# Four graph attention layers on one core: the third layer's destination row as transposes with permuted output, and orders of their own for the first and last iterations

## The chip, the core and the metric

The program runs on one core of one Trainium2 chip. The metric is the device time of one execution in microseconds. Six workers of the core appear in the texts: TensorE (PE; PEld is its weight load), ScalarE (ACT), VectorE (DVE), GpSimd (POOL), SyncE (SP, which here issues every DMA) and the DMA engines. Each engine works through its own instructions in program order and meets the others at semaphores.

## The reference

For 16 graphs of 512 nodes with 256 features and one shared adjacency matrix, four layers follow one another, each ending in `x = layernorm(x + layer(x))`.

```python
x = _layernorm(x + L0(x))   # one head, h = x W (128 wide), e = self + neighbour, leaky_relu 0.2, softmax over
                            # neighbours, output [attention @ h, h]
x = _layernorm(x + L1(x))   # 8 heads of 32: q, k, v with biases, masked softmax(q k^T / sqrt(32)) v, then Wo
x = _layernorm(x + L2(x))   # one head, Wh = x W, e = src_i + dst_j, leaky 0.2, masked softmax, @ Wh
x = _layernorm(x + L3(x))
# L3, for h in 4 heads (256 wide), then once more with W_out over the 1024 joined features:
#   Wh = x W_h;  e[i, j] = f1[i] + f2[j];  e = where(e > 0, e, 0.01 e);  e = where(adj > 0, e, -1e9)
#   out_h = elu(softmax_j(e) @ Wh)
# then y = relu(out w1 + b1) w2 + b2 + out, and a layernorm with gamma and beta
```

All arithmetic is in float32.

## The kernel before

A graph's work is cut into five parts, and 19 iterations (t = -2 to 16) run them as a pipeline: part a (layer 0) of graph t + 2, part f (layers 1 and 2) of graph t + 1, part b (the four heads of layer 3) of graph t, and parts c (layer 3's output head) and e (the feed-forward part, the last two layernorms and the store) of graph t - 1. So iteration -2 has part a alone, -1 has a and f, 0 has a, f and b, 1 to 13 have all five, 14 has no a, 15 has neither a nor f, and 16 has only c and e.

A part is a fixed list of stages, and on each engine it is a generator that yields after each step. What sets the order in which parts share an engine is `TURNS`: for each engine a string such as "9f 2b 5f 2b 3f 4b 1e", read as nine steps of part f, two of b, and so on; a part without steps left is skipped. The same strings serve every iteration. Within a part the order never changes.

Names that the prediction uses:

- A stage "wh" multiplies the nodes by the weights (L496; for part c L506, over the joined heads `ht`); the result has two more columns, the source and destination terms f1 and f2.
- "fbc" makes the destination row: f2 as one row over all 512 nodes in every partition, in one PSUM bank. For parts a, f and c it is four transposes of a broadcast column (`turn`, L436). For part b it is L472: four matmuls with the broadcast column as weights and `ident_cs`, an identity with permuted columns, as the moving operand. ScalarE then adds f1 and takes the leaky slope for four tiles of nodes (L717), VectorE adds the mask and takes the maxima (L915), ScalarE the exponentials (L725).
- For part b and for layer 1 the probabilities are then turned by VectorE in blocks of 32 x 32 (L933, "turn" and "round"), and DMAs on SyncE's queue move the blocks to their places (L387, four per half, from Sb to ptb for part b, from Sf to ptf for part f). That is why part b's row has its columns in the order (c, s) rather than (s, c): 512 columns stand as c of 4, j of 4 tiles, s of 32.
- L576 are layer 1's scores, eight rounds of four; L592 its attention ("hattn"), L560 part b's attention ("attn"), L990 the product with the spread reciprocals ("zbc", L436 from RZb), then ELU (L757, L760 on ScalarE, L960 on VectorE).
- GpSimd makes the -0.5 powers of the layernorms (L878), adds part a's nodes to x, adds BETA (L861) and spreads reciprocals for part f (L871).
- PSUM is three rings of banks, "s" (4), "x" (2) and "b" (2). A stage that fills a bank waits until the bank's last reader is done.

## Time and profile before

| what | us |
|---|---|
| median of 3 runs | 2624.13 |
| the three runs | 2625.95, 2624.13, 2607.86 |
| the profiled execution | 2615.55 |
| its span, first to last instruction | 2613.7 |
| TensorE busy | 2289.8 |
| VectorE busy | 1796.1 |
| ScalarE busy | 1536.1 |
| GpSimd busy | 259.6 |

The busy times are of one profiled execution and overlap one another. The mean granted TensorE clock was 0.956 of full speed. Float32 matmuls appear in the trace as two records each (two passes), transposes as one; "x8" in a row of L472 is therefore four matmuls. "issue" as a releaser means that the profile shows nothing that the engine waited for.

### The profile page before, as it was taken

To read this page: it belongs to the slowest core of one execution; us is meant where nothing else is said; L and a number is where in the kernel's file an instruction comes from. 1 tells how busy PE (TensorE), PEld (TensorE's weight loads), DVE (VectorE), ACT (ScalarE), POOL (GpSimd) and SP (SyncE) were. 2 spreads that over 40 slices of the span, in tenths; PEclk is the share of its full clock that TensorE was granted. 3 is DMA by queue.
4 is the path that set the end of the run, shared out by engine and by line. 5 is a ranking of instruction groups with operands and counts; after the bars stand their busy time and mean duration, and the time that the engine had idled before them with its cause. 6 is when DMAs were issued, how large, how long until landed. Compare 5 with 4: busy or idle time off the path is not lost. (4 is left out here: it accounts for less than half of the span.)

```text
span 2613.7 us, 34564 instructions
## 1 busy us (share of the span) xinstructions
PE 2289.8 (88%) x10892; PEld 1501.9 (57%) x10892; DVE 1796.1 (69%) x4497; ACT 1536.1 (59%) x3461; POOL 259.6 (10%) x184
## 2 busy tenths in 40 slices
PE   7568989899898989999898989989899998978875
PEld 5244656556475656657565665747566574745634
DVE  3548587776868777686877777686776768676342
ACT  2427476674748566574847657484765748465432
POOL 0000101001010100111010100101010010101000
PEclk7679999999999999999999999999999999989898
DMA  5406153342616244251615334161433416143020
GB/s 160 112 24 146 41 122 72 92 107 57 143 40 142 53 111 100 65 129 33 158 45 120 82 80 114 38 157 49 113 81 81 114 44 150 41 113 81 25 49 16
DMA packets 231764, 228.68 MB, mean 87 GB/s; under 512 B 26272, under 2 KB 226208, under 8 KB 231200
## 3 DMA queue, kind: packets, MB, share of 16 engines
q1 hardware_dynamic: 231584, 226.48, 36.2%
q8 instruction: 89, 1.46, 0.2%
q14 instruction: 91, 0.75, 0.1%
HBM read 16.66 MB, written 8.39 MB: 10 GB/s over the span
## 5 line engine op out<-in xcount | busy, mean ns | idle before, releaser
L560 PE MATMUL b_ring<-ptb,whb 128*128 128x512 f32 x1024 | 476.1, 612 | 70.8 <-issue 51.6
L736 ACT ACTIVATE Zf<-Zf,GQ 128x512 f32<-128x512 f32 x512 | 364.8, 714 | 133.9 <-DVE GQ L923 133.9
L933 DVE STREAM_TRANSPOSE Sf<-Zf 128x512 f32<-128x512 f32 x512 | 336.4, 690 | 90.1 <-DMA ptf<-Sf 83.6
L560 PEld LDWEIGHTS b_ring<-ptb,whb 128*128 128x128 f32 x1024 | 190.7, 195 | 298.5 <-issue 298.5
L923 DVE CUSTOM_DVE_ANT_1 Zf<-s_ring,mask 128x512 f32<-128x512 f32 x512 | 322.6, 681 | 57.5 <-PE s_ring L576 57.4
L496 PE MATMUL b_ring<-W,xtb 128*128 128x258 f32 x1024 | 278.4, 407 | 69.3 <-ACT Zb L717 39.5
L496 PEld LDWEIGHTS b_ring<-W,xtb 128*128 128x128 f32 x1024 | 187.5, 197 | 180.5 <-ACT Zb L717 46.0
L725 ACT ACTIVATE Zb<-Zb,Gb 128x512 f32<-128x512 f32 x320 | 229.4, 722 | 53.1 <-DVE Gb L915 52.7
L702 ACT ACTIVATE whb<-b_ring 128x258 f32<-128x258 f32 x320 | 117.7, 379 | 231.8 <-PE b_ring L506 184.5
L717 ACT ACTIVATE Zb<-b_ring,whb 128x512 f32<-128x512 f32 x320 | 199.7, 688 | 56.2 <-issue 24.1
L506 PE MATMUL b_ring<-W,ht 128*128 128x258 f32 x1024 | 228.1, 380 | 3.8 <-DVE pre L990 3.8
L915 DVE CUSTOM_DVE_ANT_1 Zb<-Zb,mask 128x512 f32<-128x512 f32 x256 | 171.8, 696 | 69.1 <-ACT Zb L717 69.1
L506 PEld LDWEIGHTS b_ring<-W,ht 128*128 128x128 f32 x1024 | 192.7, 189 | 33.0 <-DVE pre L990 4.6
L757 ACT ACTIVATE ex<-pre 128x1024 f32<-128x1024 f32 x80 | 84.5, 1056 | 181.1 <-DVE pre L990 181.0
L576 PE MATMUL s_ring<-qkt 32*128 32x512 f32 x1024 | 157.9, 687 | 32.3 <-DVE GQ L923 30.7
L933 DVE STREAM_TRANSPOSE Sb<-Zb 128x512 f32<-128x512 f32 x256 | 165.0, 682 | 4.1 <-ACT Zb L725 4.0
L871 POOL COPY rzx<-rzs 128x512 f32<-128x512 f32 x32 | 29.6, 926 | 1297.2 <-DVE rzs L948 1297.2
L592 PE MATMUL x_ring<-ptf,whf 128*32 128x512 f32 x1024 | 128.0, 644 | 9.0 <-issue 8.9
L990 DVE TENSOR_TENSOR pre<-b_ring,rzbb 128x512 f32<-128x512 f32 x128 | 85.3, 685 | 54.8 <-PE b_ring L560 54.8
L960 DVE SCALAR_TENSOR_TENSOR ht<-ex,pre 128x1024 f32<-128x1024 f32 x64 | 77.3, 1208 | 63.7 <-ACT ex L760 63.7
L915 DVE CUSTOM_DVE_ANT_0 Zf<-Zf,mask 128x512 f32<-128x512 f32 x128 | 113.1, 906 | 7.5 <-ACT Zf L717 7.5
L545 PE MATMUL b_ring<-whb,ptb 128*128 128x256 f32 x512 | 116.2, 385 | 0.0
(125 smaller groups left out, 3689.1 us busy)
## 6 DMA issues: line engine op xcount, KB each, us to landing
ptf<-Sf SPq DMA_DIRECT2D x1024, 128.0 KB, 2.7
ptb<-Sb SPq DMA_DIRECT2D x512, 128.0 KB, 2.7
x_in<-x_dram SPq DMA_DIRECT2D x16, 512.0 KB, 3.5
out_dram<-ob SPq DMA_DIRECT2D x16, 512.0 KB, 2.6
W<-w_dram SPq DMA_DIRECT2D x2, 1024.0 KB, 11.8
Zb<-adj_dram SPq DMA_DIRECT2D x1, 1024.0 KB, 6.3
ht<-w3t_dram SPq DMA_DIRECT2D x1, 1024.0 KB, 7.2
ht<-w4t_dram SPq DMA_DIRECT2D x1, 1024.0 KB, 9.7
```

The source lines that it names most:

```text
L496: last = pe.matmul(job.bank[:, t % per * n:(t % per + 1) * n], src[:, k, t * P:(t + 1) * P], wt, start=k == 0, stop=k == K - 1)
L506: last = pe.matmul(jobs["c", b, "wh", H3, t].bank[:, 0:D + 2], ht[:, k, t * P:(t + 1) * P], W4[:, k, :], start=k == 0, stop=k == H3 * K - 1)
L560: last = pe.matmul(job.bank[:, :], whb[:, h % 2, j, k * P:(k + 1) * P], ptb[:, :, :, j, :].rearrange("p a t r -> p t a r"), start=j == 0, ...
L576: pe.matmul(job.bank[:, :], qkt[rows, 0, m, t * P:(t + 1) * P], qkt[rows, 1, m, :], start=True, stop=True).then_inc(job.full, 1)
L592: last = pe.matmul(job.bank[DH * g:DH * (g + 1), :], whf[:, j, DH * h:DH * (h + 1)], ptf[:, :, :, g, j, :], start=j == 0, stop=j == T - 1)
L702: act.activation(dst, src, ACT.Copy).then_inc(job.drained, 1)
L717: act.activation(z[:, t, :], job.bank[:, :], ACT.Prelu, bias=whs[:, t, n:n + 1], alpha=slope(part)).then_inc(done, 1)
L725: act.activation(z[:, t, :], z[:, t, :], ACT.Exp, bias=G[part][:, which(part, h), t:t + 1], scale=-1.0, accum_out=ZS[part][:, which(part, ...
L736: act.activation(z, z, ACT.Exp, bias=GQ[:, q % 2, g:g + 1], scale=-1.0, accum_out=zs1[:, t, HG * m + g:HG * m + g + 1]).then_inc(probs["f" ...
L915: dve.tensor_tensor_reduce(zt, zt, masked, -1.0, 3e38, ALU.add, ALU.min, G[part][:, which(part, h), t:t + 1]).then_inc(maxed[part].sem, 1)
L923: dve.tensor_tensor_reduce(by_c(Z["f"][:, g, :]), by_c(job.bank[:, :]), in_order(mask[:, t, :]), -SCALE, 3e38, ALU.add, ALU.min, GQ[:, q % ...
L933: dve.transpose(S[part][:, half, :, tile].rearrange("p c j r -> p c (j r)"), by_c(Z[part][:, t])).then_inc(turned(part, n, t)[0], 1)
```

## The change

It has three parts. Part b's "fbc" becomes four transposes with the plain identity, whose output is written with the columns permuted: element (s, c) of a tile goes to column (c, j, s) of the bank, so that neighbours of the transpose's output lie 128 columns apart. `ident_cs` and the GpSimd copy that made it go. And `TURNS` becomes six tables, chosen by `phase(t)`: "begin" for iterations -2 and -1, "first" for 0, "middle" for 1 to 13, "late", "last" and "end" for 14, 15 and 16. The strings of "middle" differ from the old ones too.

```diff
+PHASES = ("begin", "first", "middle", "late", "last", "end")
 TURNS = {
-    "sp": "9f 2b 5f 2b 3f 4b 1e",
...
-    "pool": "4f 1e 1a 1f 1e 1b 1e 1f",
...
+    "middle": {
+        "sp": "9f 2b 5f 2b 3f 4b 1e",
...
+        "pool": "5f 3e 1f 1a 1b",
...
+    "late": {
+        "sp": "8f 2b 4f 2b 4f 4b 1e 1f",
...
-def turns(engine):
-    return [turn[-1] for turn in TURNS[engine].split() for _ in range(int(turn[:-1]))]
+def phase(t):
+    if t <= 0:
+        return "first" if t == 0 else "begin"
+    return "middle" if t < B - 2 else ("late", "last", "end")[t - B + 2]
+
+
+def turns(engine, t):
+    return [turn[-1] for turn in TURNS[phase(t)][engine].split() for _ in range(int(turn[:-1]))]
...
-            pe.wait_ge(s_id, 4)
+            pe.wait_ge(s_id, 3)
...
                     if part == "b":
-                        last = pe.matmul(job.bank[:, :].rearrange("p (c j s) -> p j c s", c=G4, j=T)[:, t], column,
-                                         ident_cs[:, :], start=True, stop=True)
+                        last = pe.transpose(job.bank[:, :].rearrange("p (c j s) -> p j s c", c=G4, j=T)[:, t], column,
+                                            ident[:, :])
...
-            pool.wait_ge(s_id, 2)
-            pool.tensor_copy(ident_cs[:, :].rearrange("p (c s) -> p c s", c=G4),
-                             ident[:, :].rearrange("p (s c) -> p c s", c=G4)).then_inc(s_id, 1)
-            pool.wait_ge(s_id, 4)
+            pool.wait_ge(s_id, 3)
```

How the tables move instructions is seen at three places. The lines of the changed kernel lie about 75 further down (L387 becomes L464, L436 L513, L472 L549, L496 L573, L545 L622, L576 L653, L592 L669, L631 L708).

SyncE, iteration 14, before (ptf is part f's, ptb part b's):

```order
L387 DMA ptf<-Sf 128x1x256 x36
L387 DMA ptb<-Sb 128x1x256 x8
L387 DMA ptf<-Sf 128x1x256 x20
L387 DMA ptb<-Sb 128x1x256 x8
L387 DMA ptf<-Sf 128x1x256 x8
L387 DMA ptb<-Sb 128x1x256 x16
```

and now:

```order
L464 DMA ptf<-Sf 128x1x256 x32
L464 DMA ptb<-Sb 128x1x256 x8
L464 DMA ptf<-Sf 128x1x256 x16
L464 DMA ptb<-Sb 128x1x256 x8
L464 DMA ptf<-Sf 128x1x256 x16
L464 DMA ptb<-Sb 128x1x256 x16
```

Four transfers of part f that stood ahead of part b's head 0, and eight that stood ahead of head 1, stand behind them. In the iterations before it both kernels have 32, 8, 20, 8, 12, 16.

TensorE, iteration -1, from the last layer 1 attention on, before (Zf with ident are transposes of part a's probabilities first and of part f's last; qkt,ptf is part a's attention, whf,ptf part f's):

```order
L592 MATMUL x_ring<-ptf,whf 32x512 x16
L436 MATMUL x_ring<-ident,Zf 128x128 x4
L631 MATMUL s_ring<-WO,xtf 128x256 x8
L436 MATMUL x_ring<-ident,Zf 128x128 x12
L436 MATMUL x_ring<-ident,xf 128x128 x8
L545 MATMUL s_ring<-qkt,ptf 128x128 x16
L496 MATMUL s_ring<-W,xtf 128x258 x8
L436 MATMUL x_ring<-ident,whf 128x128 x4
L436 MATMUL x_ring<-ident,Zf 128x128 x16
L545 MATMUL s_ring<-whf,ptf 128x256 x16
L436 MATMUL x_ring<-ident,xf 128x128 x8
L436 MATMUL b_ring<-ident,xb 128x128 x4
```

and now, up to iteration 0's first transposes for part f:

```order
L669 MATMUL x_ring<-ptf,whf 32x512 x16
L708 MATMUL s_ring<-WO,xtf 128x256 x8
L513 MATMUL x_ring<-ident,xf 128x128 x8
...
L513 MATMUL x_ring<-ident,whf 128x128 x4
L513 MATMUL x_ring<-ident,Zf 128x128 x4
L622 MATMUL s_ring<-qkt,ptf 128x128 x16
L513 MATMUL x_ring<-ident,Zf 128x128 x16
L622 MATMUL s_ring<-whf,ptf 128x256 x16
L513 MATMUL b_ring<-ident,xb 128x128 x8
L573 MATMUL b_ring<-W,xtb 128x258 x2
L513 MATMUL x_ring<-ident,xf 128x128 x8
```

Part a's transposes and attention go from ahead of part f's weights W to inside and behind them, and part b's transposes and first tile come ahead of part f's next transposes.

TensorE, a steady iteration, from part c's attention to head 0's, before:

```order
L545 MATMUL b_ring<-whb,ptb 128x256 x16
L576 MATMUL s_ring<-qkt 128x512 x4
L496 MATMUL b_ring<-W,xtb 128x258 x8
L472 MATMUL b_ring<-ident_cs,whb 128x4x32 x4
L576 MATMUL s_ring<-qkt 128x512 x4
L496 MATMUL b_ring<-W,xtb 128x258 x4
L576 MATMUL s_ring<-qkt 128x512 x4
L496 MATMUL b_ring<-W,xtb 128x258 x4
```

and now:

```order
L622 MATMUL b_ring<-whb,ptb 128x256 x16
L653 MATMUL s_ring<-qkt 128x512 x4
L573 MATMUL b_ring<-W,xtb 128x258 x8
L549 MATMUL b_ring<-ident,whb 128x32x4 x4
L653 MATMUL s_ring<-qkt 128x512 x4
L573 MATMUL b_ring<-W,xtb 128x258 x2
L653 MATMUL s_ring<-qkt 128x512 x4
L573 MATMUL b_ring<-W,xtb 128x258 x6
```

The scores of the next round go out after one tile of head 1's nodes, not after two.

VectorE, the same place, between the maxima of rounds 3 and 5 (Zf is part f's tile, Zb part b's): before, two maxima L915 on Zb stand ahead of the reciprocals for GpSimd (rzs) and two behind them.

```order
L948 RECIPROCAL rzs<-zs 128x4x4
L915 ISA Zb,Gb<-Zb,mask 128x512
L915 ISA Gb 128x1
L915 ISA Zb,Gb<-Zb,mask 128x512
L915 ISA Gb 128x1
L933 STREAM_TRANSPOSE Sb<-Zb 128x4x128 x2
L933 STREAM_TRANSPOSE Sf<-Zf 128x4x128
L933 STREAM_TRANSPOSE Sb<-Zb 128x4x128 x2
L933 STREAM_TRANSPOSE Sf<-Zf 128x4x128
```

Now all four stand ahead (the last is shown), and the block transposes follow one another:

```order
L989 ISA Zb,Gb<-Zb,mask 128x512
L989 ISA Gb 128x1
L997 ISA Zf,GQ<-s_ring,mask 128x512
L997 ISA GQ 128x1
L1022 RECIPROCAL rzs<-zs 128x4x4
L1007 STREAM_TRANSPOSE Sb<-Zb 128x4x128 x4
L1016 RECIPROCAL RZb<-ZSb 128x4
L1007 STREAM_TRANSPOSE Sf<-Zf 128x4x128 x4
```

Two maxima moved up past the reciprocals, and two of part f's transposes down past part b's.

## Rows read from the trace of the kernel before

**Rows 1.** Busy time by stretch: from:to, length, engines (instructions), clock, DMA share, GB/s.
```profile
core 0: us, PE busy (x) PEld busy (x) DVE busy (x) ACT busy (x) POOL busy (x), PEclk, DMA share, GB/s
...
35.00:168.40 133.40, 77.23 (x344) 45.27 (x344) 67.25 (x176) 44.77 (x110) 8.53 (x7) 0.70 0.29 67
168.40:307.30 138.90, 116.93 (x529) 70.02 (x530) 90.31 (x213) 80.63 (x185) 9.11 (x6) 0.91 0.41 95
307.30:2267.30 1960.00, 1804.31 (x8789) 1186.58 (x8788) 1457.63 (x3649) 1242.03 (x2809) 211.68 (x143) 0.99 0.38 91
...
2267.30:2426.20 158.90, 135.07 (x602) 84.91 (x601) 106.84 (x268) 87.29 (x197) 14.35 (x10) 0.95 0.35 83
2426.20:2551.30 125.10, 91.96 (x334) 61.59 (x332) 50.22 (x122) 52.74 (x109) 8.08 (x5) 0.89 0.16 38
```

**Rows 2.** Groups by form: count, busy us, mean ns of one, idle before.
```profile
L472 PE MATMUL b_ring<-ident_cs,whb 128*128 128x128 f32 x512 | 74.2, 284 | 1.6 <-ACT whb L702 1.0
...
L436 PE MATMUL b_ring<-ident,RZb 128*128 128x128 f32 x256 | 40.2, 281 | 11.7 <-DVE RZb L942 11.7
...
L915 DVE CUSTOM_DVE_ANT_1 Zb<-Zb,mask 128x512 f32<-128x512 f32 x256 | 171.8, 696 | 69.1 <-ACT Zb L717 69.1
...
L861 POOL TENSOR_TENSOR xb<-xb,BETA 128x1024 f32<-128x1024 f32 x16 | 40.8, 2548 | 0.0
```

**Rows 3.** TensorE's waits, steady iterations (307.3 to 2267.3): total us, times, longest.
```profile
PE b_ring L496 <- ACT Zb L717: 32.8, 13, 2.6
PE b_ring L560 <- issue: 30.7, 35, 2.0
PE x_ring L436 <- POOL rzx L871: 23.0, 14, 2.8
PE b_ring L496 <- DVE pre L990: 20.2, 16, 1.9
```

**Rows 4.** TensorE's timeline, steady iteration 8: start, length, records, idle before.
```profile
1410.89 1.14 PE L496 MATMUL b_ring<-W,xtb 128*128 128x258 f32 x4 [2.55 <-ACT Zb L717]
...
1426.68 3.67 PE L560 MATMUL b_ring<-ptb,whb 128*128 128x512 f32 x8 [1.37 <-issue]
...
1437.48 1.14 PE L576 MATMUL s_ring<-qkt 32*128 32x512 f32 x8 [0.16 <-DVE GQ L923]
...
1447.07 0.60 PE L436 MATMUL b_ring<-ident,RZb 128*128 128x128 f32 x4
1447.51 1.06 PE L472 MATMUL b_ring<-ident_cs,whb 128*128 128x128 f32 x8
1448.40 0.60 PE L436 MATMUL x_ring<-ident,qkt 128*128 128x128 f32 x4
1449.42 7.11 PE L560 MATMUL b_ring<-ptb,whb 128*128 128x512 f32 x16 [0.42 <-DMA ptb<-Sb]
```

**Rows 5.** SyncE's queue, iteration 14: start, length, issues.
```profile
2304.47 28.94 SPq L387 DMA_DIRECT2D ptf<-Sf  x31
2333.50 6.46 SPq L387 DMA_DIRECT2D ptb<-Sb  x8
```

**Rows 6.** TensorE's timeline, iteration 14, heads 0 and 1 of part b.
```profile
2342.21 6.57 PE L560 MATMUL b_ring<-ptb,whb 128*128 128x512 f32 x8 [8.17 <-issue]
...
2368.62 8.75 PE L560 MATMUL b_ring<-ptb,whb 128*128 128x512 f32 x16 [3.61 <-DMA ptb<-Sb]
```

**Rows 7.** TensorE's timeline, iterations -1 and 0.
```profile
134.71 4.46 PE L545 MATMUL s_ring<-qkt,ptf 128*128 128x128 f32 x32
139.00 3.65 PE L496 MATMUL s_ring<-W,xtf 128*128 128x258 f32 x16
...
146.76 1.97 PE L436 MATMUL x_ring<-ident,Zf 128*128 128x128 f32 x8 [3.27 <-ACT Zf L725]
...
168.44 2.21 PE L436 MATMUL x_ring<-ident,xf 128*128 128x128 f32 x8 [9.15 <-DVE xf L1029]
...
290.17 5.18 PE L560 MATMUL b_ring<-ptb,whb 128*128 128x512 f32 x8 [3.08 <-issue]
```

**Rows 8.** TensorE's timeline, the start of iteration 16.
```profile
2551.28 14.19 PE L506 MATMUL b_ring<-W,ht 128*128 128x258 f32 x64 [3.78 <-DVE pre L990]
```

More of the change, by code:

```diff
@@ L72 @@
 ITERATIONS = range(-2, B + 1)
+PHASES = ("begin", "first", "middle", "late", "last", "end")
 TURNS = {
[10 rows of a table removed]
-}
-def turns(engine):
-    return [turn[-1] for turn in TURNS[engine].split() for _ in range(int(turn[:-1]))]
+    "begin": {
[13 rows of a table added]
+    },
+    "first": {
[11 rows of a table added]
+    },
+    "middle": {
[10 rows of a table added]
+    },
+    "late": {
[10 rows of a table added]
+    },
+    "last": {
[12 rows of a table added]
+    },
+    "end": {
[13 rows of a table added]
+    },
+}
+def phase(t):
[4 more added lines that the diff above has]
+    return [turn[-1] for turn in TURNS[phase(t)][engine].split() for _ in range(int(turn[:-1]))]
 def take_turns(engine, steps):
@@ L96, in take_turns @@
         parts = {p: steps(p, t + AHEAD[p], STAGES[p]) for p in STAGES if 0 <= t + AHEAD[p] < B}
-        for p in turns(engine):
+        for p in turns(engine, t):
             next(parts.get(p, iter(())), None)
@@ L144, in place_jobs @@
         parts = {p: fillings(p) for p in STAGES if 0 <= t + AHEAD[p] < B}
-        for p in turns("pe"):
+        for p in turns("pe", t):
             for key in next(parts.get(p, iter(())), ()):
@@ L185, in graph_layers @@
         ident = sb("ident", [P, P])
-        ident_cs = sb("ident_cs", [P, P])
         minus_half = sb("minus_half", [P, T])
```

74 rows, old and new, of the table TURNS are left out of this document.

## The prediction

> **What bounds the kernel now.** I read the profile by iteration first. The kernel has 19 of them, and each engine goes through an order of its own that one table sets. The stretches from one start of L506 to the next (for the first two, from part f's first transposes on) [rows 1] show a start of 133.4 + 138.9 us (iterations -1 and 0), thirteen steady iterations in 1960.0 us (150.8 each), and an end of 158.9 + 125.1 us for iterations 14 and 15 and then the short iteration 16. In a steady one TensorE is busy for 138.8 us of 150.8 and VectorE for 112.1, so TensorE has 12.0 us of gaps. In iterations -1 and 0 it has 56.2 and 22.0 us, in 14 and 15 it has 23.8 and 33.1. The reader is to see two regimes: in the middle TensorE nearly bounds and its work counts; at both ends it waits on a chain, and the order counts.
>
> The waits of the steady stretch [rows 3] say where the 12.0 us lie: per iteration 2.5 us at L496 until ScalarE has drained the bank of the destination row, 2.4 at L560 put down to "issue" (in the timeline this is the wait for the transposed blocks, whose DMA lands then), 1.8 until GpSimd has spread the reciprocals, 1.6 until VectorE's product L990, and smaller ones. The timeline of one iteration [rows 4] shows two of them 16 us apart, 2.55 and 1.37 us. That stretch isn't bound by TensorE: every round of part f puts eight block transfers into SyncE's one queue, in which a transfer takes some 0.8 us to issue (8 in 6.46 us [rows 5]), and VectorE stands between the rounds.
>
> Behind it the four heads of part b form a loop: attention (L560), product, ELU, block transpose, DMA, attention of the next head. In [rows 4] L560 of heads 0 and 1 starts at 1426.68 and 1449.42, 22.7 us apart, with a wait of only 0.42 us before the second: TensorE arrives just ahead of the data.
>
> **The change part by part.**
>
> *The destination row as a transpose.* It removes 256 matmuls that run as 512 passes, 74.2 us busy, and puts 256 transposes in their place. The nearest row is the transpose of another broadcast column into the same ring, 256 records in 40.2 us [rows 2]. So TensorE sheds 34.0 us, 2.1 per graph, four times 0.53. In the timeline the eight passes take 0.89 us (1447.51 to 1448.40), the four transposes before them 0.44 (1447.07 to 1447.51) [rows 4], the same difference.
>
> What of it lies on the path? L717 starts earlier by 0.5 us for each head. For head 0 the next thing, its maxima on VectorE, stands behind rounds that the DMA queue paces. For heads 1 to 3 the loop above sets the pace, and the row isn't in it. A saving there turns into a longer wait before L560 unless the new order fills it, and it does in part: one more transpose group of part a (0.44 us) stands ahead of L560 of head 2. I take half of the saving, 1.0 us per steady iteration, with the ends 0 and 2.1.
>
> The new output pattern has a price that no row shows. Before, each matmul wrote four runs of 32 neighbouring columns; now neighbours lie 128 columns apart. Below: a transpose as [rows 2], 157 ns each, and there is no reason for a gain under that. Above: twice that. L576 writes four banks at once, 512 columns in two passes each, in 1.14 us [rows 4], 4096 columns or 0.28 ns per column; a transpose at 0.44 us per 512 columns asks for 0.86 ns per column. The writing side is thus used at a third of what it has borne, though with neighbouring columns. I take no added price.
>
> The Trainium skill ("PSUM — Partial Sum Buffer", Specifications (TRN2)) speaks against the change: PSUM's lines hold 8 bytes, and any non-contiguous pattern slows matmuls significantly. It gives no figure, and no run here shows single-column runs. Were every transpose to take twice its time, the first term would be nothing.
>
> *Constants.* The copy that made the permuted identity goes from GpSimd's start (one instruction); TensorE waits for the first weights there. Nothing.
>
> *The middle order.* Most of it is as it was. TensorE runs one L496 tile, then the round's scores, then three tiles, instead of two, scores, two, so the scores no longer wait behind the bank that ScalarE drains (2.55 us). VectorE does all four maxima of head 0 before the reciprocals and then its four block transposes in a row. Before, between the reciprocals and the last of these stood two maxima and one transpose of part f. Two more maxima now stand ahead (171.8 / 256 = 0.67 us each [rows 2], 1.3 in all) and three instructions of about that size fewer behind; the blocks reach the queue about 1 us earlier. The reciprocals for GpSimd come that much later, so of the 2.55 and of GpSimd's 1.8 us little is won. I take the wait at L560 (1.37 us) as gone by 1.1 us, with the ends -0.5 and 3. On GpSimd the addition of BETA (40.8 / 16 = 2.55 us [rows 2]) now stands between the last power of part f and the next iteration's first. I cost it at nothing, since VectorE writes its normalised rows and takes the next statistics meanwhile; were that cover gone, part f's transposes would come up to 2.6 us later. Thirteen iterations x (1.0 + 1.1) = 27.3 us.
>
> *Iteration 14.* This is the clearest place. Part f loads no next x there, so it has one step fewer on SyncE, and the common table's "9f" lets the first half of round 4 in ahead of head 0 of part b: 36 transfers stand in a row, then 8. The first row of [rows 5] is one unbroken run of issues for part f until 2333.5, and only then come head 0's; L560 waits 8.17 us [rows 6] where it waits 1.37 in the middle [rows 4]. Its own table gives 32 and 8, so 6.8 us of it go. The four transfers left behind come to part f later, which I cost at nothing as long as part b's heads are the longer chain; otherwise 2 to 3 us. The feed-forward part's sums and statistics move up in VectorE's queue, partly between head 2's block transposes, about 1 us against; the destination rows give 1.0, and the second head's wait for DMA, 3.61 us [rows 6], shrinks by 2. Sum 9, ends 3 and 14.
>
> *Iteration -1.* Part a's attention (L545, 134.71 to 139.00) stands between part f's transposes and its L496 [rows 7], though L496 needs only those transposes and their copy. Now it stands behind the destination row, where TensorE idles 3.27 us for ScalarE. That frees some 3.3 us (4.3 less a copy of 1), less three groups of part a's transposes (0.44 us each [rows 4], twice that at the lower clock: 2.0) that go into L496, but one such group leaves the place ahead of part f's output projection (0.7). Two exponentials of the last round no longer queue behind part a's evacuations on ScalarE, an estimate of 2. Sum 4, ends 0 and 8.
>
> *Iteration 0.* The 9.15 us gap before 168.44 [rows 7] gets part b's two transpose groups and its first L496 tile (0.9 + 0.9 + 1.2 us, an estimate from the same rows at the lower clock), 3 us that no longer stand in part f's way, and part b starts earlier, which takes up most of its wait of 3.08 us for head 3's blocks [rows 7]. Sum 6, ends 0 and 14.
>
> *Iteration 15.* Ahead of the last products L990 of head 3 stand the feed-forward part's statistics and outputs on VectorE; L506 waits 3.78 us for L990 [rows 8]. Most of them now stand earlier. Gain 3.5; three outputs now stand inside head 2's block transposes and may take 1.5 back. Ends 1 and 6. Iteration 16 has only parts c and e, one chain, in the same order: nothing.
>
> The sum: 27.3 + 9 + 4 + 6 + 3.5 = 49.8 us. The profiled execution took 2615.55 us (a span of 2613.7 and 1.85 around it), 8.6 below the median of 2624.13; the runs lie between 2607.86 and 2625.95. From its own time it comes to 2565.8, and with the same offset to the median to **2574 us**.
>
> **The rivals.** *The orders give more than the work removed*, because I let half of the 34 us die and took only 1.1 us of the steady waits. If the whole 2.1 us counts, L560 gives its 1.1, and the waits of 2.5 and 1.8 us close by half, a steady iteration gives 5.3 us, 69 in all, and with 22.5 at the ends 2624 - 92 = 2532 us. For it speaks that TensorE is busy 92% of a steady iteration; against it that the loop of part b leaves under 1 us before L560. Chance 0.18.
>
> *The middle hides everything.* The freed TensorE time goes into longer waits for blocks, and the 1 us on VectorE is lost again to SyncE's queue, which sends eight transfers per round either way. Then only the ends count: 2624 - 22.5 = 2602 us. For it speak the waits of 0.42 us before L560, just in time. Chance 0.22.
>
> *The strided output costs.* At twice the time of a transpose, fbc's TensorE time is 80 us against 74: the first term is gone and turns to a loss of 0.4 per graph, 2624 - 50 + 13 + 6 = 2593, inside the range. **The other side**: at four times, 628 ns, the 256 transposes take 161 us, 87 more than now, and in the middle, where TensorE is the bound, 70 of them count. That beats the orders' 37: 2624 + 70 - 37 = 2657 us. It decides from about 3.8 times on (152 us of transposes, a net loss of 26). Chance of about twice 0.08, of 3.8 times and up 0.05.
>
> *The change doesn't do what it says*: the ends' own tables only move the waits, and what is left is half of the 34 us of TensorE time, 2624 - 17 = 2607 us. Chance 0.05.
>
> **How the numbers follow.** My forecast has 0.42. The range of 0.8 reaches from 2540, most of the first rival, to 2612, all of the second and the fifth; it leaves out the four-fold price and the far end of the first. A measurement of this kernel can tell about 1%, 26 us, from no change. Faster by over 1%, under 2598: the forecast (nearly all of 0.42), the first rival, most of the twofold price, a third of the second, 0.74. Within 1%: the rest of the second, the fifth, part of the others, 0.20. Slower: 0.06.
>
> **What would show it.** The destination row's group with 256 records near 40 us; 80 or more would mean the strided price. A steady iteration of 148.7 us, with TensorE busy about 136.7; 150.5 would mean the second rival. In iteration 14 a wait before L560 of head 0 near 1.5 us and a length near 150; in iteration 15 L506 starting without the 3.78 us. In iteration -1 L496 right after the transposes of xf, and 129 us. I would be wrong if an order puts an instruction with a late input ahead of the head loop on VectorE or GpSimd, which shows as a new wait that repeats thirteen times.

## The result and the profile after

The changed kernel takes 2655.42 us (median of four runs, 2653.08 to 2659.96) against 2622.11 for the kernel before: 1.0139 times as long, 95% interval 1.0098 to 1.018. It is 1.4% slower, where 2574 us were predicted. Its profiled execution took 2654.61 us, with a span of 2652.8.

The busy time of the same stretches as in [rows 1], for the kernel after (columns: from:to, length, each engine's busy time and instructions, clock, DMA share, GB/s):

```profile
core 0: us, PE busy (x) PEld busy (x) DVE busy (x) ACT busy (x) POOL busy (x), PEclk, DMA share, GB/s
33.50:157.00 123.50, 73.72 (x345) 43.03 (x346) 62.61 (x163) 44.43 (x110) 7.14 (x6) 0.72 0.32 73
157.00:295.10 138.10, 115.50 (x513) 70.12 (x514) 90.50 (x223) 80.72 (x186) 9.46 (x7) 0.87 0.41 96
295.10:2313.10 2018.00, 1809.01 (x8581) 1183.55 (x8580) 1458.51 (x3652) 1243.57 (x2808) 186.72 (x141) 0.97 0.37 88
2313.10:2465.70 152.60, 132.47 (x585) 83.75 (x585) 109.93 (x270) 86.86 (x196) 17.79 (x12) 0.97 0.37 87
2465.70:2591.10 125.40, 91.86 (x318) 59.35 (x317) 49.34 (x123) 51.07 (x107) 7.88 (x5) 0.85 0.16 38
```

Against [rows 1] the two ends gained: iteration -1 is 9.9 us shorter, iteration 14 is 6.3. The middle lost: 2018.0 us in place of 1960.0, 4.5 in each of thirteen iterations (155.2 against 150.8). There TensorE is busy for 1809.0 us, 4.7 more than before, although its work is 208 passes smaller, and the granted clock is 0.97 where it was 0.99.

What TensorE waits for in that middle stretch (total us, times, longest), to be laid beside [rows 3]:

```profile
PE x_ring L513 <- POOL rzx L945: 49.4, 16, 4.4
PE x_ring L513 <- DVE xf L1103: 44.6, 12, 3.7
PE b_ring L637 <- issue: 26.8, 19, 2.3
PE s_ring L653 <- DVE GQ L997: 22.5, 13, 1.7
```

The wait for ScalarE's bank (32.8 us in [rows 3]) is gone from the list. At the head of an iteration there is a new one: the transposes of `xf`, x normalised for the next graph, wait up to 3.7 us for VectorE. Before, the same transposes waited 0.82. Here are those rows of TensorE's timeline, before and then after (start, length, records, idle before):

```profile
919.48 1.64 PE L436 MATMUL x_ring<-ident,xf 128*128 128x128 f32 x8 [0.82 <-DVE xf L1029]
920.97 3.65 PE L506 MATMUL b_ring<-W,ht 128*128 128x258 f32 x16
```

```profile
926.33 2.21 PE L513 MATMUL x_ring<-ident,xf 128*128 128x128 f32 x8 [3.71 <-DVE xf L1103]
928.33 4.19 PE L583 MATMUL b_ring<-W,ht 128*128 128x258 f32 x16
```

The wait is 2.9 us longer, and after it the same 8 transposes and 16 passes (8 matmuls) take 1.1 us more. The busy time of the stretch behind the wait, before and then after, has the granted clock as its third column from the right:

```profile
919.50:923.00 3.50, 3.50 (x18) 2.75 (x19) 1.50 (x4) 0.60 (x1) 2.36 (x1) 1.00 0.48 124
```

```profile
926.30:930.00 3.70, 3.67 (x14) 3.07 (x15) 1.55 (x4) 0.60 (x1) 2.34 (x1) 0.58 0.38 141
```

It is 0.58 behind the long wait, for the most part the lower of TensorE's two levels (1.2 GHz), and 1.00 behind the short one.

Why VectorE is late is read from its own rows. VectorE's timeline of the kernel before, at the end of an iteration, where it writes the rows of the second normalisation (`xb`):

```profile
1063.46 0.73 DVE L1029 TENSOR_SCALAR xb<-yf,MVf,RSf 128x256 f32<-128x256 f32 x2 [1.12 <-POOL RSf L878]
...
1064.76 0.73 DVE L1029 TENSOR_SCALAR xb<-yf,MVf,RSf 128x256 f32<-128x256 f32 x2
```

The same rows of the kernel after:

```profile
1074.71 3.62 DVE L1103 TENSOR_SCALAR xb<-yf,MVf,RSf 128x256 f32<-128x256 f32 x2 [1.12 <-POOL RSf L952]
...
1078.58 0.72 DVE L1103 TENSOR_SCALAR xb<-yf,MVf,RSf 128x256 f32<-128x256 f32 x2
```

Two rows take 3.62 us in place of 0.73, as busy time and not as idle time ahead of them. GpSimd's timeline of the kernel after shows what runs beside them:

```profile
1073.67 1.01 POOL L952 TENSOR_TENSOR RSf<-VEf,minus_half 128x4 f32<-128x4 f32 x1 [6.97 <-DVE VEf L1084]
1074.64 1.18 POOL L922 TENSOR_TENSOR x_in<-x_in,qkt 128x512 f32<-128x512 f32 x1
1075.78 2.40 POOL L935 TENSOR_TENSOR xb<-xb,BETA 128x1024 f32<-128x1024 f32 x1
```

GpSimd's third power, which releases VectorE's rows, is now followed at once by two additions: layer 0's projection to x (1.18 us) and BETA (2.40). An iteration earlier the chain of waits of the kernel after has the two rows one by one:

```profile
916.76 1.01 POOL RSf L952
...
917.80 1.17 DVE xb L1103
...
918.98 2.44 DVE xb L1103
```

The first takes 1.17 us, the second 2.44: each about as long as the addition beside it. The groups of the kernel after show the additions' price for all iterations, and the destination row's price as well (count, busy us, mean ns):

```profile
L549 PE MATMUL b_ring<-ident,whb 128*128 128x128 f32 x256 | 44.1, 286 | 2.6 <-ACT whb L779 2.4
L1103 DVE TENSOR_SCALAR xb<-yf,MVf,RSf 128x256 f32<-128x256 f32 x64 | 60.7, 991 | 16.9 <-POOL RSf L952 16.8
L1103 DVE TENSOR_SCALAR xf<-yf,MVf,RSf 128x256 f32<-128x256 f32 x64 | 49.8, 817 | 16.2 <-POOL RSf L952 16.2
L1096 DVE SCALAR_TENSOR_TENSOR ob<-ob,RSe,xb 128x256 f32<-128x256 f32 x64 | 26.9, 479 | 0.5
L989 DVE CUSTOM_DVE_ANT_0 Zf<-Zf,mask 128x512 f32<-128x512 f32 x128 | 83.7, 683 | 26.1 <-ACT Zf L794 26.1
```

A second group is stretched, the rows of the first normalisation (`xf<-yf`): B2's addition now stands behind the second power. The kernel before had collisions too, in other rows:

```profile
L915 DVE CUSTOM_DVE_ANT_0 Zf<-Zf,mask 128x512 f32<-128x512 f32 x128 | 113.1, 906 | 7.5 <-ACT Zf L717 7.5
L1022 DVE SCALAR_TENSOR_TENSOR ob<-ob,RSe,xb 128x256 f32<-128x256 f32 x64 | 56.4, 939 | 0.6
L1029 DVE TENSOR_SCALAR xf<-yf,MVf,RSf 128x256 f32<-128x256 f32 x64 | 27.9, 439 | 14.7 <-POOL RSf L878 14.7
L1029 DVE TENSOR_SCALAR xb<-yf,MVf,RSf 128x256 f32<-128x256 f32 x64 | 23.3, 408 | 18.0 <-POOL RSf L878 18.0
```

VectorE is as busy in the middle as it was (1458.5 against 1457.6 us). The change moved the stretched time from part a's maxima (`Zf`) and the feed-forward part's rows (`ob`) to the two normalisations.

### The profile page after: what moved, and what is told of

It reads as the page before. It is cut to its first block, busy times and chain, and to the rows that moved or that the text cites. A ratio compares the mean times of both kernels' runs of the same rounds, so it can differ in the third digit from the quotient of the medians.

```text
span 2652.8 us, 34051 instructions
## 1 busy us (share of the span) xinstructions
PE 2285.6 (86%) x10636; PEld 1492.4 (56%) x10636; DVE 1793.9 (68%) x4497; ACT 1535.3 (58%) x3461; POOL 236.5 (9%) x183
## 4 chain that ended last, share of the span: by engine, by line
PE 34%; DVE 22%; issue 21%; ACT 8%; SPq 4%; DMA 4%; POOL 3%; DVEq 0%; POOLq 0%; ACTq 0%
PE b_ring L637 5%; SPq L464 4%; PE b_ring L583 4%; DVE Zf L997 4%; PE s_ring L697 4%; DMA ptf<-Sf 4%; DVE Sf L1007 3%; PE x_ring L669 3%; PE x_ring L513 3%; DVE Zb L989 3%; PE s_ring L653 2%; PE s_ring L573 2%; PE s_ring L708 2%; ACT Zf L813 2%; PE b_ring L513 2%
## 5 line engine op out<-in xcount | busy, mean ns | idle before, releaser
L573 PE MATMUL b_ring<-W,xtb 128*128 128x258 f32 x1024 | 269.5, 402 | 29.0 <-ACT whb L779 18.0
L573 PEld LDWEIGHTS b_ring<-W,xtb 128*128 128x128 f32 x1024 | 190.1, 196 | 145.3 <-issue 73.5
L583 PE MATMUL b_ring<-W,ht 128*128 128x258 f32 x1024 | 246.1, 401 | 0.8 <-issue 0.8
L583 PEld LDWEIGHTS b_ring<-W,ht 128*128 128x128 f32 x1024 | 206.8, 204 | 35.2 <-issue 1.6
L653 PE MATMUL s_ring<-qkt 32*128 32x512 f32 x1024 | 155.1, 675 | 57.1 <-DVE GQ L997 56.2
L669 PE MATMUL x_ring<-ptf,whf 128*32 128x512 f32 x1024 | 136.9, 682 | 3.8 <-issue 3.6
L945 POOL COPY rzx<-rzs 128x512 f32<-128x512 f32 x32 | 19.6, 612 | 1291.7 <-DVE rzs L1022 1291.7
L1133 DVE TENSOR_SCALAR qkt<-s_ring,BQK 128x512 f32<-128x512 f32 x32 | 24.0, 751 | 154.8 <-PE s_ring L697 154.8
L779 ACT ACTIVATE ptf<-x_ring 128x512 f32<-128x512 f32 x128 | 73.4, 598 | 88.2 <-PE x_ring L513 88.1
L1034 DVE SCALAR_TENSOR_TENSOR ht<-ex,pre 128x1024 f32<-128x1024 f32 x64 | 80.3, 1254 | 60.7 <-ACT ex L837 60.7
```

Source lines behind the costliest of these rows:

```text
L573: last = pe.matmul(job.bank[:, t % per * n:(t % per + 1) * n], src[:, k, t * P:(t + 1) * P], wt, start=k == 0, stop=k == K - 1)
L583: last = pe.matmul(jobs["c", b, "wh", H3, t].bank[:, 0:D + 2], ht[:, k, t * P:(t + 1) * P], W4[:, k, :], start=k == 0, stop=k == H3 * K - 1)
L653: pe.matmul(job.bank[:, :], qkt[rows, 0, m, t * P:(t + 1) * P], qkt[rows, 1, m, :], start=True, stop=True).then_inc(job.full, 1)
L669: last = pe.matmul(job.bank[DH * g:DH * (g + 1), :], whf[:, j, DH * h:DH * (h + 1)], ptf[:, :, :, g, j, :], start=j == 0, stop=j == T - 1)
L779: act.activation(dst, src, ACT.Copy).then_inc(job.drained, 1)
```

## The experiments

Theory A: an addition on GpSimd holds up the VectorE row that runs at the same time, and the change put two of them beside rows that part f waits for. Rival B: the loss is in VectorE's own order (the softmax reciprocals, and with them GpSimd's spread `rzx`, come later). Rival C: the transposes cost more than they save. In GpSimd's strings an f is, in this order, part f's first power, the addition of BO, two spreads, the second and the third power; an e is B2's addition and two powers; the a is layer 0's addition to x (the expectations call it the attention's), the b is BETA's. Each run is compared with the kernel before on the same chip; "steady" is the mean of iterations 1 to 13 of its profile, worked out as in [rows 1].

| run | median us (range) | ratio to before, 95% interval | steady us |
|---|---|---|---|
| after | 2655.42 (2653.08 to 2659.96) | 1.0139, 1.0098 to 1.018 | 155.2 |
| e1_pool_undone | 2589.82 (2588.68 to 2593.35) | 0.9882, 0.9856 to 0.9909 | 150.7 |
| e2_before_new_pool | 2664.02 (2657.72 to 2666.7) | 1.0164, 1.0137 to 1.019 | 154.1 |
| e3_transposes_alone | 2624.56 (2612.12 to 2637.77) | 1.0012, 0.9993 to 1.0031 | 151.7 |
| e4_new_ends_alone | 2601.56 (2598.82 to 2609.13) | 0.9934, 0.9913 to 0.9955 | 151.3 |
| e5_beta_among_transposes | 2593.28 (2590.03 to 2594.24) | 0.9884, 0.9858 to 0.9909 | 150.5 |
| e6_beta_quarter | 2630.04 (2620.93 to 2635.64) | 1.0032, 1.0014 to 1.005 | 153.0 |
| e7_pool_undone_matmul | 2593.12 (2591.41 to 2594.74) | 0.9886, 0.9857 to 0.9915 | 150.7 |
| e8_reciprocals_early | 2589.16 (2587.78 to 2595.35) | 0.9878, 0.9851 to 0.9904 | 150.7 |
| e9_b2_collision_alone | 2592.78 (2588.54 to 2594.31) | 0.9884, 0.986 to 0.9908 | 150.4 |
| e10_beta_collision_alone | 2638.91 (2631.28 to 2641.83) | 1.0059, 1.004 to 1.0077 | 153.9 |
| e11_no_collision | 2565.72 (2561.18 to 2567.49) | 0.9776, 0.9754 to 0.9798 | 148.7 |
| e12_before_no_collision | 2589.78 (2586.23 to 2592.93) | 0.987, 0.9848 to 0.9893 | 149.2 |
| e13_no_collision_matmul | 2573.26 (2563.01 to 2580.24) | 0.9804, 0.9779 to 0.9829 | 148.9 |
| e14_no_collision_old_middle | 2577.73 (2575.83 to 2581.21) | 0.9831, 0.9816 to 0.9845 | 149.8 |

**GpSimd's order undone.** One string of the middle table:

```diff
-        "pool": "5f 3e 1f 1a 1b",
+        "pool": "4f 1e 1a 1f 1e 1b 1e 1f",
```

> The changed kernel, with GpSimd's order in the thirteen middle iterations as it was before: its two additions (x plus attention, and BETA) stand ahead of the powers of the feed-forward part again, and not behind part f's second power. Theory A (the additions on GpSimd hold up VectorE's normalised rows that run at the same time; in the changed trace two such rows take 3.6 us where they take 0.73, TensorE then waits 3.7 us for xf instead of 0.8, and its clock falls for a while): 2.9 us of wait and about 1.5 us of lower clock go per middle iteration, 13 x 4.4 = 57, so about 2600 us, with an xf wait of 0.8 us. Rival B (the loss is in VectorE's order: the softmax reciprocals come later and TensorE waits 3.9 us per iteration for the spread rows): the freed time is waited for at the next place, 2645 to 2655 us. Rival C (the transposes' strided output costs somewhere): 2655 us, and no wait moves.

2589.8 us, 65.6 less than the changed kernel and 10 less than expected. In its profile the rows of both normalisations take 410 ns each again; the longest wait for `xf` is 0.8 us, as in the kernel before; the wait for the spread rows stays (46.2 us in the middle, 16 times), so B didn't make the loss. Its middle:

```profile
295.70:2254.30 1958.60, 1782.97 (x8581) 1165.37 (x8580) 1464.69 (x3652) 1245.61 (x2808) 200.87 (x143) 0.98 0.38 91
```

**The same string in the kernel before**, the mirror of it:

```diff
-    "pool": "4f 1e 1a 1f 1e 1b 1e 1f",
+    "pool": "5f 3e 1f 1a 1b",
```

> The kernel before, with nothing changed but GpSimd's order, which is the changed kernel's middle order in all iterations. Theory A: two rows of the second normalisation take about 3.6 us again, xf is waited for some 3.7 us instead of 0.8, and each of the middle iterations gets 2.9 to 4.4 us longer: 2622 + 38 to 57, 2660 to 2680 us. Rivals B and C: GpSimd is idle for 90% of the time and its order does nothing, 2622 us within 5.

2664.0 us, 42 more than before and inside theory A's range, by eleven steps of an engine that is busy for 9% of the time. Its group of `xb` rows and its longest wait in the middle:

```profile
L1029 DVE TENSOR_SCALAR xb<-yf,MVf,RSf 128x256 f32<-128x256 f32 x64 | 66.5, 1080 | 18.0 <-POOL RSf L878 18.0
```

```profile
PE x_ring L436 <- DVE xf L1029: 51.2, 22, 3.7
```

**A shorter addition at the same place.** BETA for one of four tiles:

```diff
-  pool.tensor_tensor(xb[:, b % 2], xb[:, b % 2], row(BETA), ALU.add)...
+  pool.tensor_tensor(xb[:, b % 2, 0], xb[:, b % 2, 0], BETA[:, :], ALU.add)...
```

> The changed kernel, in which BETA is added to one of the four row tiles only (this part of the computation is left out: the residual of three tiles lacks BETA); all orders as changed. The addition shrinks from 2.40 to some 0.6 us at the same place. Theory A (the row of VectorE ends when the addition ends): the four rows of the second normalisation take 4.4 - 1.8 = 2.6 us per iteration, xf is waited for 1.8 us less (1.9 instead of 3.7), and with a little of the clock the time falls by 13 x 1.8 to 2.4: 2620 to 2632 us. If what counts is that anything at all stands behind the power on GpSimd, or where it stands in VectorE's order: 2650 to 2655 us.

2630.0 us, 25 less, inside A's range. The `xb` rows follow the additions beside them. VectorE and GpSimd of this run, at the place where the kernel after has 3.62 us for two rows and 2.40 for BETA:

```profile
1061.12 1.99 DVE L1103 TENSOR_SCALAR xb<-yf,MVf,RSf 128x256 f32<-128x256 f32 x2 [1.12 <-POOL RSf L952]
```

```profile
1061.05 1.18 POOL L922 TENSOR_TENSOR x_in<-x_in,qkt 128x512 f32<-128x512 f32 x1
1062.19 0.78 POOL L935 TENSOR_TENSOR xb<-xb,BETA 128x256 f32<-128x256 f32 x1
```

BETA's addition is 1.62 us shorter, and so the two rows are, by 1.63. Layer 0's addition is as long as it was, and the row beside it still takes about 1.2 us.

And the wait for `xf` at the head of the next iteration:

```profile
PE x_ring L513 <- DVE xf L1103: 25.2, 12, 2.1
```

The wait for `xf` falls from 3.7 to 2.1 us at the longest, with no instruction at another place.

**The parts of the change one by one.** The transposes with the old orders everywhere, and then the new orders in the first and last iterations alone:

```diff
+TURNS = {p: OLD for p in PHASES}      # e3_transposes_alone
+TURNS["middle"] = OLD                 # e4_new_ends_alone
```

> The changed kernel's transposes with the orders of before in all iterations: the first part of the change by itself. The prediction's first term (half of 34 us of TensorE time): about 2605 us. If the waits in the middle hide it all: 2622 us. Rival C (strided output costs): above 2630 us.

> The transposes, the new orders of the first and last iterations, and the middle order of before: only the middle table is undone. From the two traces the ends gave 18.9 us (39.1 us longer in all, 58.0 in the middle). If the middle order alone loses: 2622 - 19 = 2603 us without anything from the transposes, about 2587 with half of their 34 us. If the transposes or the ends' orders are at fault: 2640 us or more.

The transposes alone gave nothing (1.0012 times, 0.9993 to 1.0031). The middle of e3_transposes_alone beside [rows 1] and [rows 3]:

```profile
304.10:2276.70 1972.60, 1793.53 (x8582) 1164.19 (x8582) 1458.47 (x3649) 1241.64 (x2809) 211.90 (x143) 0.98 0.38 91
```

```profile
PE b_ring L652 <- issue: 46.5, 38, 3.3
```

TensorE's busy time fell by 10.8 us, not by the 27 (13 x 2.1) that were taken out, at a clock of 0.98 in place of 0.99; the wait ahead of part b's attention rose from 30.7 to 46.5 us. The new ends took 23.0 us off (2624.6 to 2601.6), as the expectation without anything from the transposes had it. So GpSimd's string, and nothing else, turned the sign.

**Where an addition costs nothing.** BETA's addition behind the first spread, and then the other two ahead of the second:

```diff
-        "pool": "5f 3e 1f 1a 1b",
+        "pool": "3f 1b 1f 1e 1a 1f 2e 1f",      # e5_beta_among_transposes
+        "pool": "3f 1b 1a 1e 2f 2e 1f",         # e11_no_collision
```

> The changed kernel, with GpSimd's middle order rewritten: the addition of BETA straight behind the first spread of the reciprocals, where VectorE runs block transposes, and the other two additions behind the second spread, ahead of part f's second power. In e1_pool_undone (2589.8 us) the addition of BETA stood beside the feed-forward part's last rows instead, four of which took 40.2 / 11 = 3.7 us per iteration in place of 18.4 / 11 = 1.7. Theory A: those rows take 1.7 us again, the rows of both normalisations stay at 0.41 us each, and block transposes beside the addition keep their 0.6 us: 2 us of VectorE per iteration freed, off the longest chain, so 2575 to 2590 us, not above 2592. Rival (an addition slows whatever VectorE runs, block transposes too, or the wait for the second half's rows grows): 2590 to 2610 us.

> The changed kernel, with GpSimd's middle order put by the theory where VectorE runs block transposes, reads PSUM or waits: BETA behind the first spread, then the attention's addition and B2's ahead of the second spread. In e1_pool_undone and e5_beta_among_transposes two maxima of part a still take 1.8 us in place of 0.69, which this takes away too. If freed VectorE time counts anywhere in the middle: 2565 to 2585 us. If only the rows on the longest chain count, as e5_beta_among_transposes suggests: 2585 to 2595 us. If the second spread now waits behind the two additions: above 2595 us.

e5_beta_among_transposes did free the feed-forward part's rows (479 ns each, 878 in e1_pool_undone), 26 us of VectorE time, and the kernel took 2593.3 us, no less. This expectation missed, and the time lies in the rival's range, but not for the rival's reason: the block transposes kept their time. The rows that came free are waited for by nobody in time. e11_no_collision took 2565.7 us, 2.2% less than before and the fastest of all. VectorE and GpSimd in the timeline of its fourth steady iteration, where BETA now stands beside block transposes:

```profile
797.09 2.43 DVE L1007 STREAM_TRANSPOSE Sb<-Zb 128x512 f32<-128x512 f32 x4
```

```profile
797.80 2.38 POOL L935 TENSOR_TENSOR xb<-xb,BETA 128x1024 f32<-128x1024 f32 x1
```

Four block transposes take 2.43 us there, 0.61 each, as without an addition beside them (2.42 for four at 974.96 in the kernel after). And its middle:

```profile
294.80:2227.80 1933.00, 1777.52 (x8581) 1162.10 (x8580) 1399.02 (x3652) 1244.28 (x2808) 195.98 (x143) 0.98 0.39 92
```

VectorE is busy for 59.5 us less than in the kernel after, and the stretch is 85 us shorter. What it has over e5_beta_among_transposes are, in the main, part a's maxima: 83.8 us for 128 in place of 117.8, and 27.6 us of time. In the kernel before one that is held up stands so in VectorE's and GpSimd's timelines:

```profile
1005.26 2.80 DVE L915 CUSTOM_DVE_ANT_0 Zf<-Zf,mask 128x512 f32<-128x512 f32 x1
...
1007.99 0.68 DVE L990 TENSOR_TENSOR pre<-b_ring,rzbb 128x512 f32<-128x512 f32 x1
```

```profile
1005.16 2.35 POOL L867 TENSOR_TENSOR ob<-ob,B 128x1024 f32<-128x1024 f32 x1
```

The product `pre` of a head of part b stands right behind it; the head's ELU, block transposes and DMA follow from that. That this is why the maxima count and the feed-forward part's rows don't is argued from the order; no run tested it alone.

**The new order of GpSimd in the kernel before**, the same string in its one table:

> The kernel before with nothing changed but GpSimd's order, the one of e11_no_collision in all iterations. It takes away the rows of the feed-forward part that take 2.46 us in place of 0.47 and the maxima of part a that take 1.6 in place of 0.69. If those stand off the longest chain, as theory A has it: 2610 to 2625 us; if VectorE's time counts as such, 4 us in each of the middle iterations: 2570 to 2590 us.

2589.8 us: 1.3% less than before, the upper end of what I had put down for "VectorE's time counts as such". I had held part a's maxima for off the chain, and that was wrong. The string isn't free of collisions in every kernel, though: which row an addition meets depends on the other engines too. Here B2's addition stands beside a maximum of part b in each steady iteration (its group `Zb` takes 184.5 us, 171.8 in the kernel before).

**The two collisions one by one.**

```diff
-        "pool": "5f 3e 1f 1a 1b",
+        "pool": "3f 1b 1f 1a 1f 3e 1f",         # e9_b2_collision_alone
+        "pool": "4f 1e 1f 2e 1f 1a 1b",         # e10_beta_collision_alone
```

> The changed kernel, with GpSimd's middle order such that of its two collisions only the first is left: the addition of B2 stays behind part f's second power (beside the rows of the first of the two normalisations, 38.4 us in 11 iterations in place of 17.9), while BETA's addition moves behind the first spread and the attention's ahead of the second power. Theory A, both collisions counting by their own length: 13 x 1.9 = 25 us over e1_pool_undone's 2590, so 2608 to 2620 us. If only the rows that TensorE waits for at the head of an iteration count: 2590 to 2600 us.

> The changed kernel, with only the second collision left: B2's addition ahead of part f's second power as before, the attention's and BETA's additions behind the third power as in the change (the rows of the second normalisation, 47.8 us in 11 iterations in place of 16.1). Theory A: 13 x 2.9 = 38 us and up to 20 for the lower clock after the long wait over 2590: 2628 to 2645 us. If the two collisions only cost together: under 2610 us.

e9 came to 2592.8 us, in the range of the rival and not of theory A; e10 to 2638.9, in theory A's. Both expectations counted from 2590, a kernel that still had a costly collision of its own. Counted from e11_no_collision, a count made after the results, B2's collision costs 27 us (25 by its length) and the other, of layer 0's addition and BETA's, 73 (38 by its length, and 20 at most for the clock, were expected). Neither run is pure: part a's maxima still take 95.6 us in e9 and 109.4 in e10, 12 and 26 us over e11's. By what such time cost in e5 (27.6 us for 34.0), an estimate of 10 of the 27 and 21 of the 73 are theirs. What is left, 17 and 52, is less than the 89.7 us by which the kernel after, with both collisions and part a's maxima unhindered (83.7 us), lies above e11: the costs don't simply add.

**The reciprocals.** e5_beta_among_transposes with VectorE's two maxima behind them again:

```diff
-        "... 18f 1b 2f 1b 1f 1b 4f 1b 2f 5b ..."
+        "... 18f 1b 2f 1b 7f 7b ..."
```

> The kernel of e5_beta_among_transposes, with VectorE's middle order changed at one place: the reciprocals of part f's first half stand ahead of the last two maxima of head 0 again, as before. Rival B (the later reciprocals cost what TensorE waits for the spread rows, 38.0 / 11 = 3.5 us per iteration in e1_pool_undone against 19.6 / 11 = 1.8 before): the wait falls by 1.3 to 1.7 us and the time by 10 to 20 us against e5_beta_among_transposes. If head 0's block transposes, which come later by as much, take it back: within 5 us of it.

2589.2 us, 4.1 less than e5, and the ranges overlap: B is worth nothing that can be told. Nor did the wait for the spread rows fall as expected: 42.8 us in the middle against 47.8 in e5, 0.4 per iteration and not 1.3 to 1.7, where the kernel before has 23.0. The place of the reciprocals makes only a small part of that wait.

**The transposes under the new orders.** The four matmuls on the permuted identity put back into e1_pool_undone and e11_no_collision:

```diff
-    last = pe.transpose(... "p j s c" ..., column, ident[:, :])
+    last = pe.matmul(... "p j c s" ..., column, ident_cs[:, :], start=True, stop=True)
```

> The kernel of e1_pool_undone (2589.8 us) with the destination row by the four matmuls on the permuted identity, as before: what the transposes are worth under the new orders. As the prediction had it, 1 us per iteration and more at the ends: about 2605 to 2610 us. If the row's TensorE time is waited for anyway, as with the old orders (2624.6 against 2621.6): 2590 us within 5.

> The kernel of e11_no_collision (2565.7 us) with the destination row by the four matmuls on the permuted identity, as before. If TensorE's time counts once VectorE's rows are free: 13 us or more slower, 2579 to 2600 us. If the middle waits for block transposes and their transfers whatever TensorE does, as in e7_pool_undone_matmul (2593.1 against 2589.8): within 5 us of 2566.

3.3 us slower in the first, as if the row's time were waited for anyway; 7.5 in the second, between the two expectations, and there the intervals overlap (0.9754 to 0.9798, 0.9779 to 0.9829). The middle of the second lasts 1935.8 us against 1933.0, although TensorE is busy for 22.8 us more:

```profile
297.30:2233.10 1935.80, 1800.29 (x8790) 1189.24 (x8789) 1424.22 (x3652) 1244.00 (x2808) 190.40 (x143) 0.98 0.39 92
```

The two differ in one thing more. With the matmuls B2's addition falls beside a maximum of part b, and VectorE is busy for 25.2 us more; the group of these maxima, first of e11_no_collision and then of e13_no_collision_matmul:

```profile
L989 DVE CUSTOM_DVE_ANT_1 Zb<-Zb,mask 128x512 f32<-128x512 f32 x256 | 171.8, 691 | 49.8 <-ACT Zb L794 49.8
```

```profile
L992 DVE CUSTOM_DVE_ANT_1 Zb<-Zb,mask 128x512 f32<-128x512 f32 x256 | 196.2, 786 | 58.1 <-ACT Zb L795 57.9
```

Even both together lengthen the middle by only 2.8 us.

**The middle orders of the other engines.** e4_new_ends_alone with the string of e11_no_collision:

> The kernel of e4_new_ends_alone (2601.6 us: transposes, new ends, the middle order of before) with GpSimd's middle order of e11_no_collision. As e12_before_no_collision took 31 us off the kernel before: about 2570 us. If the new middle orders of TensorE, ScalarE and VectorE are worth the 14 us of the prediction: 2578 to 2584 us, that much above e11_no_collision's 2565.7; if they are worth nothing, 2561 to 2571 us.

2577.7 us, 12.0 above e11_no_collision. With GpSimd's old order the difference was 11.7 (e4 against e1). The new orders of TensorE, ScalarE and VectorE are worth some 12 us in both. The second 12 isn't theirs alone: with the old orders the same string leaves B2's addition beside part b's maxima (186.6 us, 171.8 in e11).

## Why the prediction was wrong

The four parts, from medians that lead from the kernel before to the one after (their sum is the measured difference by the way they are taken, 33.8 us against the 2621.6 of those runs):

| part | predicted | measured | runs |
|---|---|---|---|
| transposes, middle and iteration 14 | -14 | +2.9 | e3 less before |
| the ends' own orders | -21.5 | -23.0 | e4 less e3 |
| middle orders of TensorE, ScalarE, VectorE | -14.3 | -11.7 | e1 less e4 |
| middle order of GpSimd | 0 | +65.6 | after less e1 |

**The step that failed** is the one on GpSimd: "I cost it at nothing, since VectorE writes its normalised rows and takes the next statistics meanwhile". I asked only whether VectorE would wait for GpSimd's result. The rows that I named as cover are the ones that the addition stretches. The price that I gave for a lost cover, 2.6 us, was that of a queue; what happened is a row of 0.41 us that lasts as long as the addition, 2.9 us more per iteration in `xb`, (60.7 - 23.3) / 13, and 2.0 in `xf`, (49.8 - 23.5) / 13 with the 23.5 of e1_pool_undone. Then TensorE runs at the lower clock: against e1_pool_undone, whose middle has the same 8581 records in 1783.0 us, it is busy for 26.0 us more, 2.0 per iteration. B2's addition, which stretches `xf`, and layer 0's, which stretches the first `xb` row, I hadn't looked at. The sign that I named, a new wait that repeats, did come (for `xf`, 12 times), but behind a row that lasts longer, not behind one with a late input. The evidence was in the trace of before: from [rows 2] I took BETA's price, but the group that shows what it does beside VectorE, 56.4 us for 64 rows that mostly take 0.47, I didn't read.

The Trainium skill had it too, on a page that I didn't weigh: "SBUF — State Buffer", Who interferes with whom, has VectorE and GpSimd share one pair of ports that an instruction holds as an exclusive lock until it ends, against VectorE's two-port modes and its instructions with two SBUF inputs. The trace agrees: single-input fp32 rows (2.44 us) and rows and maxima with two SBUF inputs (2.47 and 2.80) are held up. That the single-input rows run in a two-port mode no run here shows by itself.

**The destination row.** The mechanism was right and its worth was not. The group is 256 records in 44.1 us, near the 40 predicted. "I take half of the saving" should have been nothing in the middle: with the old orders and with the new a steady iteration is as long with the matmuls as with the transposes (150.8 and 151.7; 150.7 and 150.7; 148.9 and 148.7). In e3_transposes_alone TensorE's wait ahead of part b's heads grew by 15.8 us in return. The second rival said so of the whole middle, and priced that at 2602. For the transposes it was right (e4_new_ends_alone, 2601.6); for the middle orders of TensorE, ScalarE and VectorE it wasn't, as e1_pool_undone lies 11.7 us lower.

**The strided price.** Not there. In the kernel after's middle stretch a transpose with single-column runs takes as long as one into neighbouring columns (duration ns min/median/max):

```profile
L549 PE MATMUL b_ring<-ident,whb x208: 272/273/323, 341.6 to 2274.5; 128*128 128x128 f32 x104
L513 PE MATMUL b_ring<-ident,RZb x208: 271/272/323, 360.9 to 2293.8; 128*128 128x128 f32 x104
```

The two groups' busy time is 35.2 and 31.8 us, 169 and 153 ns each, since neighbours overlap. Even if all of that difference were the pattern's, it would be 16 ns, 4 us for 256; but part of it is a wait inside head 0's group, whose fourth weight load stands 0.23 us until ScalarE has written `whb` (at 342.17). The measured time lies beside the 2657 us of the rival on the other side by chance; its mechanism is not what happened.

**The ends.** Their sum is right and their parts are not, so that it comes out is in part luck. Iteration -1 gained 9.9 us (4 predicted) and iteration 0 0.8 (6): what the new order fills before part f's transposes falls into the iteration before. In iteration 14 the 8.17 us of [rows 6] became 0.53, and 0.83 stands where [rows 8] have 3.78:

```profile
2385.07 7.11 PE L637 MATMUL b_ring<-ptb,whb 128*128 128x512 f32 x16 [0.53 <-issue]
...
2591.10 9.17 PE L583 MATMUL b_ring<-W,ht 128*128 128x258 f32 x41 [0.83 <-issue]
```

Iteration 14 is 6.3 us shorter with a collision ahead of it and 10.3 without (148.6 in e11), 9 predicted. Iteration 15 gained nothing (125.4 against 125.1, 3.5 predicted): TensorE's wait for the denominators `RZb` grew from 11.1 to 15.5 us there.

**The middle's orders** were sized about right: 12 us for 14.3. The way there was another: from e14_no_collision_old_middle to e11_no_collision TensorE's wait ahead of part b's heads falls by 26 us (43.5 to 17.3) and the 33.5 for ScalarE's bank go, while the one for the spread rows grows by 31 (21.1 to 52.3). The sum's steady iteration of 148.7 us with 136.7 busy is what e11_no_collision shows (148.7, 1777.5 / 13 = 136.7), but that it comes out so exactly is luck: the transposes gave nothing, and e11 lost collisions that the kernel before had.

**Still open** is what paces the 148.7 us. It isn't TensorE's work in the destination row (e13) nor, as far as e8 moved them, the late reciprocals; TensorE's largest wait there is still the one for the spread rows (52.3 us in the middle of e11, 23.0 before). Which of part b's and part f's waits for transfers comes last wasn't separated, and the change in the granted clock wasn't tried by itself.

## What to carry to other kernels

A lightly used engine can still be expensive: ask of each instruction that moves not only who waits for it, but what runs beside it, and look for groups whose mean is a multiple of what their median row takes. Put GpSimd's SBUF additions beside VectorE's block transposes or its reads of PSUM, and not beside its fp32 SBUF rows that others wait for; here three strings of eleven steps made 2566, 2590 and 2655 us out of the same instructions. Look again after every other change: the string that is free of collisions in e11 meets part b's maxima in e12, e13 and e14. And measure such an effect from a kernel that is free of it: my baseline of 2590 had a collision of its own, and made one experiment read as no effect.

## What the runs showed of the hardware

- A VectorE row of the two normalisations (one input, float32, SBUF to SBUF) that starts while a GpSimd addition runs lasts about until the addition ends: 0.41 us becomes about 1.2 beside one of 1.18, and 2.44 beside one of 2.40. A maximum with two inputs in SBUF lasts longer still (2.80 us at 1005.26 in the kernel before, 0.55 beyond the addition's end). The profile counts all that as busy time.
- Block transposes aren't held up (0.61 us each beside BETA), nor is the product that reads PSUM (0.68 us at 1007.99 in the kernel before, with layer 0's addition running from 1007.48 for 1.62 us).
- GpSimd is held up as well, as far as its rough spans tell: layer 0's addition has a mean of 1.57 us in the kernel before, beside maxima, and 1.18 in e11_no_collision. Its two groups, first of the kernel before, then of e11_no_collision:

```profile
L848 POOL TENSOR_TENSOR x_in<-x_in,qkt 128x512 f32<-128x512 f32 x16 | 25.2, 1572 | 12.3 <-ACT qkt L702 12.3
```

```profile
L922 POOL TENSOR_TENSOR x_in<-x_in,qkt 128x512 f32<-128x512 f32 x16 | 18.9, 1182 | 406.8 <-issue 394.2 <-ACT qkt L779 12.6
```
